# Spreading the quantising factors of h over the partitions: by DMA through DRAM instead of by TensorE

## What was changed

The factors no longer go through TensorE. VectorE's three diagonals (identity times hS) and the fp32 matmuls of ones with them are gone. SyncE instead stores the columns of hS to a row in DRAM (one DMA for each 128 tokens), waits until they have landed, and loads the row back into a new SBUF tile `hb`, the same row for each partition. VectorE's multiply reads `hb` instead of PSUM. The transposes of the maxima wait for the reduction of the block before instead of its multiplies, as the PSUM bank now holds only them.

```diff
+    hs_d = nc.dram_tensor("hs_dram", [NP, 384], F32, kind="Internal").ap()
...
-    diag, _ = alloc("diag", [128, 3, 128], F32)
+    hb, _ = alloc("hb", [128, 384], F32)
...
 @block.sync
+                p, r = divmod(tick - F0 - 41, HC)
+                if r == 0 and 0 <= p < NP:
+                    E.wait_ge(s_hS, p + 1)
+                    if p:
+                        E.wait_ge(s_qi, 8 * p)
+                    for tt in range(NTT[p]):
+                        E.dma_start(out=hs_d[p, 128 * tt:128 * tt + 128].rearrange("(k o) -> k o", o=1),
+                                    in_=hS[:, p, tt:tt + 1]).then_inc(s_hsd, 16)
+                    E.wait_ge(s_hsd, 16 * sum(NTT[:p + 1]))
+                    E.dma_start(out=hb[:, 0:PER[p]], in_=hs_d[p:p + 1, 0:PER[p]].broadcast_to([128, PER[p]])).then_inc(s_hb, 16)
...
 @block.vector
-                    elif r == 5:
-                        E.wait_ge(s_hS, p + 1)
-                        if p:
-                            E.wait_ge(s_sbc, p)
-                        for tt in range(NTT[p]):
-                            dg = E.tensor_scalar(diag[:, tt, :], identf[:], hS[:, p, tt:tt + 1], None, ALU.mult)
-                        dg.then_inc(s_diag, 1)
...
-                            E.wait_ge(s_sbc, p + 1)
+                            E.wait_ge(s_hb, 16 * (p + 1))
                             E.wait_ge(s_max, 7 * p + 7)
                         piece = hs[p % 3][:, 4 * b:4 * b + 4, 0:n]
-                        E.tensor_tensor(piece.bitcast(I16), piece, ps[:, 7:8, 0:n].broadcast_to([128, 4, n]), ALU.mult).then_inc(s_qi, 1)
+                        E.tensor_tensor(piece.bitcast(I16), piece, hb[:, 0:n].rearrange("p (o n) -> p o n", o=1).broadcast_to([128, 4, n]), ALU.mult).then_inc(s_qi, 1)
...
 @block.tensor
                     if p:
-                        E.wait_ge(s_qi, 8 * p)
+                        E.wait_ge(s_hmx, p)
...
-                p, r = divmod(f - 43, HC)
-                if f >= 43 and r == 0 and p < NP:
-                    E.wait_ge(s_diag, p + 1)
-                    for tt in range(NTT[p]):
-                        mm = E.matmul(ps[:, 7, 128 * tt:128 * tt + 128], onesf[:], diag[:, tt, :], start=True, stop=True)
-                    mm.then_inc(s_sbc, 1)
```

More of the change, by code:

```diff
@@ L228, in build_program @@
     s_out = semaphores("outst", 2)
-    s_mm, s_wtp, s_w1, s_mtr, s_sbc, s_wmm = (semaphore(n) for n in ("mm", "wtp", "w1", "mtr", "sbc", "wmm"))
+    s_hsd, s_hb = semaphore("hsd"), semaphore("hb")
+    s_mm, s_wtp, s_w1, s_mtr, s_wmm = (semaphore(n) for n in ("mm", "wtp", "w1", "mtr", "wmm"))
     s_ev, s_sqa, s_sqb, s_sqr, s_x3, s_rnd, s_wab, s_wtc, s_wrnd, s_tap, s_silu, s_yev = (
@@ L236, in build_program @@
         semaphore(n) for n in ("x1b", "mvv", "hx", "bn", "prod", "add", "d1", "d2", "p3", "mx", "k3"))
-    s_wsum, s_wcl, s_wq8, s_st1, s_st2, s_and, s_max, s_fold, s_hmx, s_diag, s_qi, s_qc, s_mvy, s_yad = (
-        semaphore(n) for n in ("wsum", "wcl", "wq8", "st1", "st2", "and", "max", "fold", "hmx", "diag", "qi", "qc", "mvy", "yad"))
+    s_wsum, s_wcl, s_wq8, s_st1, s_st2, s_and, s_max, s_fold, s_hmx, s_qi, s_qc, s_mvy, s_yad = (
+        semaphore(n) for n in ("wsum", "wcl", "wq8", "st1", "st2", "and", "max", "fold", "hmx", "qi", "qc", "mvy", "yad"))
     s_ini, s_pl, s_rv, s_na, s_nb, s_nc, s_ra, s_rb, s_ab, s_wsc, s_hS, s_yab = (
```

## What the kernel has to compute

```python
x = x + LN(LN(gated_shifts(LN(x))) )         # nine gates, shifted values
x = x + LN(ffn(LN(x)))

def act_quant(x):                            # one factor for each token
    scale = 127.0 / clip(max(abs(x), axis=-1), 1e-05)
    return clip(round(x * scale), -128, 127) / scale

def ffn(x):                                  # D = 1024, H = 4096
    h = einsum(act_quant(x), ternary(w1))    # bsd,hd->bsh
    h = silu(depthwise_conv1d(h))            # 3 taps along the sequence
    return einsum(act_quant(h), ternary(w2))
```

## Baseline

| | |
|---|---|
| time, median of 3 runs | 2238.15 us (2237.93 to 2240.44) |
| span of the profiled execution (slowest core) | 2232.4 us |
| TensorE busy over the span | 2071.0 us, 93% |
| VectorE busy over the span | 1599.9 us, 72% |
| TensorE, 1300 to 1340 us (w1 alone) | 20.93 of 40 us |
| VectorE, 1300 to 1340 us | 34.07 of 40 us |
| TensorE, 1520 to 1600 us (w1 and w2) | 79.55 of 80 us |
| VectorE, 1520 to 1600 us | 67.02 of 80 us |
| DMA share, 1520 to 1600 us | 0.17 |
| multiply of h by the factor, L754, 128x1536 | 1743 ns median, x80 |
| landing of the 512 KB loads of x in the second stage | 4.0 us median |
| landing of one 96 KB store | 2.0 us |

### Profiler output for the unedited kernel

How to read it: one execution, slowest core, us unless ns; L and a number is a source line. 1 busy time by engine, 2 the same in 40 slices (tenths; PEclk the granted TensorE clock), 3 DMA queues, 4 the chain that set the end, 5 groups by cost and what they waited for, 6 DMA issues and landing times.

```text
span 2232.4 us, 34530 instructions; the slowest of 8 cores (2213.3 to 2232.4 us)
## 1 busy us (share of the span) xinstructions
PE 2071.0 (93%) x10242; PEld 995.7 (45%) x10242; DVE 1599.9 (72%) x2326; ACT 1077.8 (48%) x1525; POOL 523.3 (23%) x855
## 2 busy tenths in 40 slices
PE   1999998999999899999999555999999999999998
PEld 0444443444444344444444222555555555555553
DVE  3255454387763799759985789789789788788782
ACT  0222223576755576556763675444444444444430
POOL 1000000264412466116650352101101101101111
PEclk9999999999999999999999999999999999999999
DMA  9898899999999799999986330111111111111112
GB/s 198 235 227 231 222 231 179 325 327 317 333 281 312 259 312 305 311 305 317 330 269 213 127 98 33 44 54 39 53 53 39 54 53 39 53 49 39 39 59 75
DMA packets 183718, 392.74 MB, mean 176 GB/s; under 512 B 82504, under 2 KB 90952, under 8 KB 176876
## 3 DMA queue, kind: packets, MB, share of 16 engines
q1 hardware_dynamic: 147612, 278.29, 41.6%
q10 hardware_dynamic: 34048, 91.27, 11.4%
q0 software_dynamic: 1872, 20.97, 6.0%
HBM read 308.03 MB, written 86.02 MB: 177 GB/s over the span
## 4 chain that ended last, share of the span: by engine, by line
PE 72%; DMA 11%; DVE 6%; issue 4%; SPq 2%; ACT 2%; POOL 1%; DVEq 0%; ACTq 0%; POOLq 0%
PE ps L974 33%; PE ps L1027 19%; PE ps L989 17%; DMA vr<-v_dram 4%; PE ps L964 3%; DMA wf<-w_prep 2%; SPq L345 2%; DMA gate_t<-gw_dram 2%; DMA x1T<-pr 1%; DVE cv L620 1%; DMA x1T<-x_dram 1%; DMA v_dram<-gr 1%; DVE hs L754 1%; DVE acc L614 1%; ACT cv L838 1%
## 5 line engine op out<-in xcount | busy, mean ns | idle before, releaser
L974 PE MATMUL ps<-gate_t,x1T 128*128 128x512 bf16 x4608 | 1002.6, 380 | 8.5 <-DMA gate_t<-gw_dram 7.9
L974 PEld LDWEIGHTS ps<-gate_t,x1T 128*128 128x128 bf16 x4608 | 451.2, 98 | 558.6 <-issue 21.3
L989 PE MATMUL ps<-k3w,m_t 128*128 128x386 bf16 (+1 forms) x2816 | 508.5, 324 | 70.9 <-DVE cv L620 70.3
L1027 PE MATMUL ps<-m_t,hs 128*128 128x512 fp8e4 x2048 | 489.3, 379 | 0.0
L811 ACT ACTIVATE gr<-ps 128x1024 bf16<-128x1024 f32 (+1 forms) x297 | 300.3, 1018 | 379.8 <-PE ps L974 337.4
L838 ACT ACTIVATE cv<-ps,cw_s 128x384 f32<-128x384 f32 (+1 forms) x352 | 200.8, 570 | 433.9 <-PE ps L989 433.9
L989 PEld LDWEIGHTS ps<-k3w,m_t 128*128 128x128 fp8e4 x2816 | 271.3, 98 | 297.2 <-issue 108.6
L596 DVE TENSOR_TENSOR pr<-gr,vr 128x1024 bf16<-128x1024 bf16 (+1 forms) x264 | 181.0, 686 | 224.6 <-ACT gr L811 182.4
L601 DVE SCALAR_TENSOR_TENSOR cv<-ps,cw_s,cv 128x384 f32<-128x384 f32 (+1 forms) x352 | 210.4, 598 | 148.5 <-ACT cv L838 147.3
L1027 PEld LDWEIGHTS ps<-m_t,hs 128*128 128x128 bf16 x2048 | 199.9, 98 | 205.5
L614 DVE TENSOR_TENSOR acc<-acc,pr 128x1024 f32<-128x1024 f32 (+1 forms) x231 | 280.7, 1215 | 0.0
(11 more groups left out here) (96 smaller groups left out, 1513.4 us busy)
## 6 DMA issues: line engine op xcount, KB each, us to landing
vr<-v_dram SPq DMA_DIRECT2D x288, 256.0 KB, 9.1
wf<-w_prep SPq DMA_DIRECT2D x128, 512.0 KB, 9.2
gate_t<-gw_dram SPq DMA_DIRECT2D x27, 2048.0 KB, 12.8
gate_t<-gate_prep POOLq DMA_DIRECT2D x9, 2048.0 KB, 19.9
gw_dram<-gate_t ACTq DMA_DIRECT2D x9, 2048.0 KB, 18.1
xt<-x_tm SPq DMA_DIRECT2D x32, 512.0 KB, 7.9
x_dram<-acc ACTq DMA_DIRECT2D x32, 512.0 KB, 7.7
xt<-x_dram SPq DMA_DIRECT2D x32, 512.0 KB, 4.0
```

What stands on the lines that cost most here:

```text
L974: mm = E.matmul(ps[0:P, u + h, :], gate_stationary(t, kc), gate_t[:, unit % 2, kc, 512 * h:512 * h + 512], start=(kc == 0), stop=(kc == DC ...
L989: mm = E.matmul(ps[:, 4 + f % 3, 0:w], m1_t[:, hc, 128 * kc:128 * kc + 128], k3w[p % 2][:, kc, 0:w], start=(kc == 0), stop=(kc == DC - 1))
L1027: mm = E.matmul(ps[:, u + h, :], hs[p % 3][:, kc, 128 * tt:128 * tt + 128], m2_t[:, kc, 512 * h:512 * h + 512], start=(kc == 0), stop=(kc ...
```

## On the chip

The edit cost 6.6% of the run time.

The changed kernel takes 2387.53 us (median) against 2239.3 us for the kernel before on the same chip: a ratio of 1.066 (95% interval 1.0632 to 1.0688), some 148 us slower, where 2226 us was forecast. Some executions of every kernel here are disturbed on half of the chip, and the medians over all runs hold them, so the ratios, which leave them out, are what to read.

The account below looks back on a forecast made before the run. TensorE was taken to set the pace where both products run (busy 79.55 of 80 us). 2238.15 less 9.9 for the fp32 products and 2 for block 0 gave 2226 us, 8 times in 10 between 2220 and 2234.

Parts of the forecast that it names:

- The gain: fp32 products leaving TensorE's list give 9.9 us over all blocks, and the undone knot in block 0 a net 2 us.
- reading from SBUF leaves the multiply as fast: VectorE's multiply stays at 1.75 us, reading fp32 from SBUF instead of PSUM at the same element rate.
- The mis-sized term: The row arrives from DRAM 5.5 to 6.5 us after hS: two landings of 2.0 to 2.5 us and the issues.
- no wait is left in the later blocks: After block 0, 9.4 us between hS and the first multiply cover a trip of some 6 us.
- a net gain: Block 0: stalls of TensorE (3.91 us) and VectorE (3.66 us) go, a 1 to 3 us wait remains; net 2 us.
- The forecast's own warning: Slow 4-byte store pieces: trip 13 us, VectorE stalls 3 to 4 us in 11 blocks, near 2243 us; slower 0.08.

Follow-up runs that it names:

- harmless stores: Changed kernel with its three stores of 4-byte pieces replaced by five stores of 512-byte rows, one after another, then the load of a constant row: ratio 1.0238.

## Looking back

### Why the prediction was wrong

**The main cause.** The factor hS (127 over each token's maximum) now reaches VectorE by a trip through DRAM, three stores and a load, that lasts 13 to 17 us on a core left to itself and up to 26 us beside a storing neighbour, where 9.4 us were free in most blocks. VectorE, which works in order, stood 168.4 us in all on the slowest core at the first multiply of the 11 blocks, and TensorE behind it. That is about what was lost: the kernel took 161 us more than without the wait, 148 us and the 13 us of the gain below. With the same transfers and the multiplies moved 21 us later (eight steps) the kernel took 2227 us, a ratio of 0.996 instead of 1.066.

**The gain was right.** It was forecast that the fp32 products and the waits around them give back 12 us. With the factors' row written beforehand, so that the products are gone and hardly anything waits, the kernel was 13 us faster than before (0.9941, interval 0.9913 to 0.9969); how this splits over the blocks no run shows. That reading from SBUF leaves the multiply as fast was right too: 1703 ns mean, 1695 before.

**The mis-sized term was the trip.** It was put at 5.5 to 6.5 us, two landings of 2.0 to 2.5 us and the issues, from the 2.0 us of a 96 KB store. The load took 3.7 us in the median where the row had been written beforehand. The three stores of 128 pieces of 4 bytes took 8.3 us where the load was left out, from their first issue to their landing: the bytes of a store said nothing of its time. The reason isn't the small size: pieces of 4 bytes written 512 bytes apart landed 1.1 us after the last issue, side by side in one row 6 to 9 us. Nothing in the kernel before wrote such a row.

**The step "no wait is left in the later blocks" fell with it.** The forecast set the trip against 9.4 us between hS and the first multiply. With the diagonals gone VectorE is there after 8.6 us (in one block 24.9 us less the 16.34 that it stood). On the pair of cores whose stores never met, a trip of 13 to 17 us left a wait of 4 to 9 us in the nine middle blocks, and of 10 to 13 us in the first and the last. For the first block the forecast had a wait of 1 to 3 us and a net gain; and for the later ones it read its 9.4 us from a single block, while the last two had 7.5 and 3.4 us before the change. With a trip of 12 us made of harmless stores, the kernel took 2294 us (ratio 1.0238). Against 0.9941 without a wait that is 3.0%, some 66 us, of which 54 to 59 us are VectorE's wait. The rest wasn't split up further; TensorE's lower clock is in it (0.972 granted on the slowest core, 0.988 without the wait).

**The forecast's own warning was too mild.** It named slow 4-byte pieces, a trip of 13 us, stalls of 3 to 4 us in each of 11 blocks that three PSUM banks don't cover, and 2243 us, and gave any slowdown a chance of 0.08. The trip was guessed well, and the banks do cover next to nothing: in one block of the changed kernel VectorE stood 16.34 us, TensorE went on for little more than a step, and then stood 15.82 us. But the sum doesn't follow: eleven such stalls are 33 to 44 us and make 2259 to 2270 us of 2226, not 2243. A measured wait of 5 us a block made 2294.

**What nobody had in the sum: neighbours meet.** From 2294 to 2387 us lie another 4.2% (1.066 less 1.0238), some 94 us. That is the upper figure, since the made-up trip was 1 to 3 us a block too short; in the changed kernel itself the slower core of the pair that never met ended at 2319 us, 66 us before the slowest core. So the meeting cost 66 to 94 us, and the trip by itself the rest. In the changed kernel two neighbouring cores (2k and 2k+1) whose stores begin under 3 us apart need 16.4 us or more for at least one of them, in all 19 cases; in the 25 others none needs over 13.9 us. A load beside the neighbour's stores took 13.5 to 16.2 us, and 3.8 to 4.2 us beside a neighbour's stores of 512-byte pieces. This slows the core in front, until both store together block after block; the pair that stayed 16 us and more apart ended at 2288 and 2319 us instead of 2371 to 2386 us. With the multiplies later, cores hardly stalled, neighbours kept 11 to 14 us apart, and no store took over 10.8 us. So the length of the trip alone doesn't bring them together; that the stall does is read from the traces and not shown by itself, for behind the harmless stores, with a shorter stall, neighbours drew up to 7.8 us of each other and none met. The meeting too is read from the traces; it was not brought about on purpose, and why such stores hinder one another stays open. The steps of 13 us gained and of 66 and 94 us lost make up the 148 us by the way they are taken, each between two measured kernels, so that their sum is no proof of the split.

### What to carry to other kernels

An operand that goes through DRAM costs a store, its landing and a load in a row: price each by a transfer of the same pattern, not of the same size, and compare the sum with the time between producer and consumer on the engine that works in order, in the first and last blocks too, where it can be shorter; if it doesn't fit, move the consumer, which here had eight steps to give. A column of scalars stored side by side into one short row landed several times slower here than the same scalars spread out, and slower still when the neighbouring core stored at the same time. A wait put into one engine's list is paid by all that stand behind it, and here it fed on itself: cores that stalled came into step with their neighbours until their stores met.

### What the runs showed of the hardware

Three stores of 128 pieces of 4 bytes landed 1.1 us after the last issue when each piece had 512 bytes to itself, and after 6 to 9 us when the pieces of a store filled one run of 512 bytes. The size itself costs nothing visible here. Beside a neighbouring core's stores of the second kind a load of one row to 128 partitions took 13.5 to 16.2 us, beside its stores of 512-byte pieces, made one after the other, 3.8 to 4.2 us.

TensorE falls to half its clock while it stands and comes back late. Windows of core 6 in the changed kernel, stretch, its length, busy time of TensorE (and the others), then the granted clock:

```profile
1918.00:1934.00 16.00, 12.01 (x64) 6.05 (x62) 5.86 (x10) 4.91 (x9) 0.00 (x0) 0.97 0.02 3
1934.00:1944.00 10.00, 0.00 (x0) 0.00 (x0) 0.81 (x1) 0.00 (x0) 0.00 (x0) 0.50 0.70 72
1944.00:1956.00 12.00, 9.78 (x43) 4.76 (x44) 10.27 (x16) 4.90 (x8) 3.71 (x6) 0.74 0.00 0
1956.00:1980.00 24.00, 23.71 (x127) 12.05 (x125) 23.99 (x36) 9.63 (x18) 3.85 (x5) 1.00 0.14 45
```

The clock is at 0.50 (1.2 GHz) over 10 us of standing, 0.74 in the mean over the 12 us after, and full again beyond. In the block of 1508 us the first eight matmuls after the stall took 2.73 us instead of 1.47. So a stall of that kind costs more than its length; how much more was not measured by itself.
